# Attention with nine places for key tiles in place of eight, and one buffer for the copies of output and sums

## The diff under test

The ring has nine places: eight in `pt` as before and a ninth in `pt_last`, at 196 KB. For room there, the copies of output and sums share one buffer at 194 KB, each waiting for the other's store; a buffer of stage E moves by 2 KB. The wait and index expressions follow the new ring size, and the first write to the ninth place waits for stage A's stores.

```diff
-RING = 8
+RING = 9
-    pt = m.sb("pt", [P, RING, GH, TB], 114 * KB)
+    pt = m.sb("pt", [P, RING - 1, GH, TB], 114 * KB)
+    pt_last = m.sb("pt_last", [P, GH, TB], 196 * KB)
-    o_sb, d_sb = (m.sb(n, [P, TB], at * KB) for n, at in (("o_sb", 194), ("d_sb", 202)))
+    o_sb = d_sb = m.sb("od_sb", [P, TB], 194 * KB)
+    def tile(u, kt):
+
+        at = (NK * u + kt) % RING
+        return pt_last[:] if at == RING - 1 else pt[:, at, :, :]
         act.wait_ge(pv_done, NK * u + RING - 1)
         act.wait_ge(o_stored, 16 * (u + 1))
+        act.wait_ge(d_out, 16 * (u + 1))
         act.activation(o_sb[:], ps_o[:, 0, :], ACT.Copy).then_inc(o_read, 1)
     def read_denominators(act, u):
         act.wait_ge(d_ps, u + 1 + 1)
         act.wait_ge(d_out, 16 * (u + 1))
+        act.wait_ge(o_stored, 16 * (u + 2))
         act.activation(d_sb[:], ps_s[:, SUMS_AT % LEAD, :], ACT.Copy).then_inc(d_read, 1)
+
+    assert (NK * UNITS + 1) % RING == 0
...
+                if u == 0 and kt == RING - 1:
+                    stage_a["stored"](act, NB * NJ - 1)
-                    act.activation(pt[:, kt % RING, h, :], ps_s[:, score_place(i) % LEAD, :], ACT.Exp,
+                    act.activation(tile(u, kt)[:, h, :], ps_s[:, score_place(i) % LEAD, :], ACT.Exp,
-        pool.tensor_tensor(acc[u % 2][:], acc[u % 2][:], pt[:, (2 * n + 3) % RING, :, :], ALU.add).then_inc(pool_added, 1)
+        pool.tensor_tensor(acc[u % 2][:], acc[u % 2][:], tile(u, 2 * n + 3), ALU.add).then_inc(pool_added, 1)
-            pool.dma_start(pt[:, kt % RING, :, :], pt[:, (kt - 1) % RING, :, :], accum_op=ALU.add).then_inc(pair_in[g % 2], 16)
+            pool.dma_start(tile(u, kt), tile(u, kt - 1), accum_op=ALU.add).then_inc(pair_in[g % 2], 16)
-                                             pt[:, n % RING, h, :], start=n == 0, stop=n == NK - 1)
+                                             tile(u, n)[:, h, :], start=n == 0, stop=n == NK - 1)
-    h_hi = [m.sb(f"h_hi{s}", [P, KT, TB], at * KB, F32R) for s, at in enumerate((58, 194))]
+    h_hi = [m.sb(f"h_hi{s}", [P, KT, TB], at * KB, F32R) for s, at in enumerate((58, 196))]
-            b["slot_free"](act, UNITS, n)
+            b["slot_free"](act, UNITS, n + 1)
```

More of the change, by code:

```diff
@@ L899, in first_pair @@
             pool.wait_ge(d_ps, u + 1)
-            pool.tensor_tensor(acc[u % 2][:], pt[:, 0, :, :], pt[:, 1, :, :], ALU.add).then_inc(pool_added, 1 if u else 2)
+            pool.tensor_tensor(acc[u % 2][:], tile(u, 0), tile(u, 1), ALU.add).then_inc(pool_added, 1 if u else 2)
         def fold_pair(u, n):
```

## What the kernel has to compute

```python
tp = _swiglu(time_emb @ w_t1 + b_t1) @ w_t2 + b_t2
shift1, scale1, shift2, scale2 = jnp.split(tp, 4, axis=-1)
h = _rmsnorm(x, g1) * (1.0 + scale1[:, None, :]) + shift1[:, None, :]
x = x + _mha(h, w_qkv, b_qkv, w_ao, b_ao, n_head)       # rotary embedding, softmax(q k / sqrt(32)) v
h = _rmsnorm(x, g2) * (1.0 + scale2[:, None, :]) + shift2[:, None, :]
x = x + _ffn(h, w_fc, b_fc, w_fo, b_fo)                 # a * silu(gate), 512 -> 2 x 2048 -> 512
```

## Baseline

| what | value |
|---|---|
| median of 3 runs | 3174.51 us (3170.92 to 3187.06) |
| the profiled execution's own time | 3184.58 us |
| its span in the profile | 3182.5 us |
| busy share of the span: TensorE, VectorE, ScalarE, GpSimd | 96%, 58%, 49%, 53% |
| mean DMA rate | 145 GB/s |
| chain that ended last: TensorE, GpSimd, DMA, issue | 40%, 28%, 20%, 8% |
| granted TensorE clock, mean | 0.979 |

### Its profile

How to read it: one execution, slowest core, us unless ns; L and a number is a source line. 1 busy time by engine, 2 the same in 40 slices (tenths; PEclk the granted TensorE clock), 3 DMA queues, 4 the chain that set the end, 5 groups by cost and what they waited for, 6 DMA issues and landing times.

```text
span 3182.5 us, 39621 instructions
## 1 busy us (share of the span) xinstructions
PE 3057.4 (96%) x14977; PEld 2050.7 (64%) x14977; DVE 1859.4 (58%) x2970; ACT 1548.0 (49%) x2837; POOL 1679.6 (53%) x718
## 2 busy tenths in 40 slices
PE   7989999999999999999999999799999999999999
PEld 5767655545555555555555554578888888888887
DVE  4668677877878787878878874643333333222222
ACT  4333366766767676767767766432222222111111
POOL 4654578888888888888888888521212200000000
PEclk9999999999999999999999999899999999999999
DMA  6765498898998989989899888532222201121110
GB/s 238 226 180 159 135 194 187 183 198 165 204 191 181 199 182 196 190 179 203 181 199 191 191 198 175 143 112 80 80 80 80 73 20 40 67 84 61 53 53 27
DMA packets 172325, 460.07 MB, mean 145 GB/s; under 512 B 24020, under 2 KB 57896, under 8 KB 140200
## 3 DMA queue, kind: packets, MB, share of 16 engines
q0 software_dynamic: 32256, 234.90, 37.1%
q1 hardware_dynamic: 139352, 221.60, 23.5%
q10 hardware_dynamic: 528, 1.05, 0.1%
HBM read 141.86 MB, written 80.74 MB: 70 GB/s over the span
## 4 chain that ended last, share of the span: by engine, by line
PE 40%; POOL 28%; DMA 20%; issue 8%; DVE 2%; ACT 1%; SPq 0%; POOLq 0%; DVEq 0%; ACTq 0%
POOL b_acc L883 20%; DMA b_pt<-b_pt 19%; PE e_g L1557 11%; PE e_a L1557 11%; PE e_y L1568 10%; POOL b_acc L900 4%; PE e_p L1502 2%; POOL a_q_lo L366 2%; PE a_qk L561 1%; POOL a_yq L359 1%; PE b_s L990 1%; PE b_o L1038 1%; PE a_tv L583 1%; POOL b_pt L906 1%; PE e_y L1502 0%
## 5 line engine op out<-in xcount | busy, mean ns | idle before, releaser
L922 DVE TENSOR_REDUCE b_mpart<-b_m 128x1 f32<-128x512 f32 x1960 | 1200.1, 679 | 331.9 <-PE b_m L974 331.6
L869 ACT ACTIVATE b_pt<-b_s 128x512 f32<-128x512 f32 x2048 | 1089.2, 602 | 427.0 <-PE b_s L990 365.5
L883 POOL TENSOR_TENSOR b_acc<-b_acc,b_pt 128x2048 f32<-128x2048 f32 x224 | 1044.9, 4665 | 227.1 <-DMA b_pt<-b_pt 226.4
L990 PE MATMUL b_s<-b_qs,b_ks 98*128 98x512 f32 x2048 | 859.2, 422 | 52.8 <-ACT b_pt L869 38.9
L974 PE MATMUL b_m<-b_ks,b_qs 96*128 96x512 f32 x1960 | 759.6, 407 | 0.0
L990 PEld LDWEIGHTS b_s<-b_qs,b_ks 98*128 98x128 f32 x2048 | 392.3, 192 | 384.8 <-issue 190.5
L1038 PE MATMUL b_o<-b_pt,b_vg 128*32 128x512 f32 x4096 | 511.0, 618 | 0.1
L974 PEld LDWEIGHTS b_m<-b_ks,b_qs 96*128 96x128 f32 x1960 | 374.8, 191 | 125.6 <-DVE b_mpart L922 55.1
L1437 DVE SCALAR_TENSOR_TENSOR e_u_lo_f<-e_a,keep_chan,e_u_lo_f 128x512 f32<-128x512 f32 x128 | 96.1, 750 | 544.1 <-PE e_a L1557 544.0
L1557 PE MATMUL e_g<-e_h_hi,e_w 128*128 128x512 f32 x1024 | 338.8, 392 | 13.7 <-DVE e_h_lo L1381 8.1
L1557 PE MATMUL e_a<-e_h_hi,e_w 128*128 128x512 f32 x1024 | 338.0, 391 | 0.0
(11 more groups left out here) (144 smaller groups left out, 2959.7 us busy)
## 6 DMA issues: line engine op xcount, KB each, us to landing
b_pt<-b_pt POOLq DMA_DIRECT2D x224, 1024.0 KB, 8.5
scratch_qk_hi<-a_q_hi SPq DMA_DIRECT2D x64, 256.0 KB
scratch_qk_lo<-a_q_lo SPq DMA_DIRECT2D x64, 256.0 KB
b_qs<-scratch_qk_hi SPq DMA_DIRECT2D x64, 256.0 KB, 6.6
b_ks<-scratch_qk_hi SPq DMA_DIRECT2D x28, 512.0 KB, 6.5
scratch_v<-a_vsb SPq DMA_DIRECT2D x32, 256.0 KB, 2.7
b_qs<-scratch_qk_lo SPq DMA_DIRECT2D x32, 256.0 KB, 9.2
b_vg<-scratch_v SPq DMA_DIRECT2D x16, 512.0 KB, 5.6
```

The source lines that it names most:

```text
L869: act.activation(pt[:, kt % RING, h, :], ps_s[:, score_place(i) % LEAD, :], ACT.Exp, scale=SCALE).then_inc(p_ready, 1)
L883: pool.tensor_tensor(acc[u % 2][:], acc[u % 2][:], pt[:, (2 * n + 3) % RING, :, :], ALU.add).then_inc(pool_added, 1)
L922: dve.tensor_reduce(mpart[n % 2][:, i // 4, i % 4:i % 4 + 1], ps_m[:, at, :], AX.X, ALU.max).then_inc(max_done, 1)
L990: pe.matmul(ps_s[:, place % LEAD, :], ks[n // NJ % 2][0:QR, h, kt * P:(kt + 1) * P], qs[n % 4][0:QR, h, :], start=True, stop=True).then_in ...
```

## Measured

Change in run time: -0.38%.

The changed kernel takes 3168.12 us against 3180.40 us for the kernel before (medians of 20 runs each). The ratio is 0.9962, 95% interval 0.9947 to 0.9976: about 12 us less. The profiled execution took 3172.68 us, with a span of 3170.5 us; the granted TensorE clock was 0.983, against 0.979. From the first to the last of GpSimd's adds of key tiles 0 and 1, attention takes 1557.9 us where it took 1572.6, so the gain lies there.

A forecast was written before the change was run, and what follows sets the result against it. The prediction took GpSimd and its DMA folds to bound attention, with DMA engines and TensorE close to their limits. Half of a 43.9 us ceiling, about 22 us, off 3,174.5 gave 3,152 us, range 3,124 to 3,180.

The forecast's parts named there:

- The limit: In attention, some 1,640 of 3,182 us: GpSimd and its DMA folds bind, about 43 us of work in a unit of about 51.
- What ScalarE's waits are worth: In attention: the ninth place can remove ScalarE's waits for GpSimd and folds, 29.3 + 11.0 us in 1,400, about 47 over 1,640.
- The path that the prediction drew from them: In attention: ScalarE's stalls make TensorE late, and GpSimd then waits for products, the same time seen again, at most 43.9 us.
- The ceiling: In attention: the most the ninth place can gain is GpSimd's idle time ahead of fold issues, waiting for products, 43.9 us.
- The half that is kept: In attention: earlier folds meet nearly full DMA engines and partly wait longer to land; half the gain stays, about 22 us.
- The shared buffer: Copies of output and sums in attention: sharing one buffer should cost nothing, as each store ends before the other copy.
- The strongest way to the other side: Output's store delayed in full DMA engines holds the sums' copy: 1 us in 31 units, no gain, 3,205 us; slower by over 0.5%: 0.08.

The follow-up runs named there:

- run 32: Not a follow-up run: the words say that TensorE had run 32 matmuls in 5 us at a granted clock of 1.00.

## Looking back

### Why the direction was right and the size too large

**The limit.** The prediction took GpSimd and its folds (the DMAs that add one key tile onto another) for the limit of attention, with TensorE close behind. That holds. With folds of half the bytes the kernel took 3126.56 us against 3177.7, and TensorE then set the pace at 48.7 us a unit of 512 queries, against 50.7. TensorE's busy time, 197 of 200 us, does not tell this slack. The Trainium skill says in Perfetto Trace Analysis, section Identifying the Most-Contended Engine, that the busy share of matmuls is no good measure of how near TensorE is to its roofline. The trace agrees: from 1,464 to 1,491 busy us in 1,500 is 1.8%, while the pace rose by 4%.

**What ScalarE's waits are worth.** The prediction said that the ninth place would remove ScalarE's waits for added and folded places, 40.3 us in 1,400. This step failed: they rose to 65.0 us. ScalarE and TensorE are faster than GpSimd with its folds, so they run ahead until the ring is full, with nine places as with eight, and wait there. Their sum is therefore no measure of a gain. The path that the prediction drew from them is in the traces all the same: ScalarE waited 3.05 us for a place, TensorE 2.47 us for ScalarE, its granted clock then stood at 0.51, and GpSimd waited for products behind that. The ninth place did not end such stalls; it let products be far enough ahead that a stall no longer reached GpSimd.

**The ceiling: the term that was mis-sized.** The prediction set it at 43.9 us, all of GpSimd's waits for products. Of these, 18.5 us lie in the first unit and at the end of attention, where the place did not help; the changed kernel still shows 19.0 there and none in between. Only 25.4 us were to be had, and 12 were measured where half of 43.9, or 22, was forecast. Even 25.4 is one execution's figure: the profiled executions of the kernel with only the copy buffer shared, and of the one with nine places but ScalarE held to the waits of eight, show 9 and 14 us between the ends, at the times of the kernel before.

**The half that is kept.** That half of 25.4 us, 13, comes near the measured 12 is luck: the share was a guess, and the reason given for it, that earlier folds meet DMA engines that are nearly full, is not borne out. The landing of a fold stayed at 8.5 us in the median. When one fold more was issued ahead of each add, the engines took it, the waits for folds fell from 240 to 2.8 us and the kernel to 3148.56 us, 20 below the changed one. A busy share of 0.92 was read as nearly full. Perfetto Trace Analysis of the Trainium skill, same section, warns that with 16 DMA engines occupancy misleads; the trace agrees, 0.93 and a faster kernel. What the traces suggest in its place: GpSimd issues a fold and only then waits for the one before, which flies all the while. A wait for products ahead of the issue is partly spent on a landing that would have been waited for anyway, so removing it lengthens the other wait: 226.4 became 240.2 us while 43.9 became 19.0. This is argued and not shown. The kernels with the lead of eight places, the kernel before among them, show 226 to 241 us of waits for folds, and 270 to 275 us of both waits against 259 in the changed kernel, but one single wait of 12 us in the last unit is in the 274 of the shared buffer alone. How the 12 us divide between the waits is open.

**The shared buffer.** It was taken to be free, and nothing speaks against it: with it alone the kernel stood at a ratio of 1.000 (0.9978 to 1.0022), with no wait for a store. The strongest way to the other side, 3,205 us, rested on such waits.

**The main cause of the outcome.** The 12 us come from the one tile of lead that ScalarE and TensorE gained: with the nine places in place but ScalarE held to the waits of eight, the ratio was 1.001 (0.9993 to 1.0027). The lead has products ready when GpSimd comes to issue a fold; the changed kernel's trace has no wait for products between the ends, where the one before has 25.4 us. The gain is small because the loop that sets the pace is left as it was. GpSimd may issue the next fold only after an add, and that add waits for the fold two issues back, so with two folds in flight a landing and an add pass for every two pairs. An estimate from the measured 8.5 us to land and 4.6 us for an add gives (8.5 + 4.6) / 2 = 6.6 us a pair, against 4.6 + 0.9 = 5.5 us of work: about 7 us of waiting in a unit of seven folds, where 226.4 us over 32 units is 7.1. The same estimate gives 4.8 us a pair for three folds in flight, (9.9 + 4.6) / 3, and for half folds, (4.9 + 4.6) / 2, both below the work, and there the waits for folds were 2.8 and 5.2 us.

### What to carry to other kernels

Before a ring is lengthened, ask which side is slower: a place more helps only where the slower side waits for the faster, and only in the steady part, so leave out the waits at the start and the end before you sum them. Where the slower side waits for a transfer that it issued itself, look at the order of its issues and waits first: compare landing plus work, divided by the transfers in flight, with the work alone. One issue moved ahead gave 20 us here on top of the 12 of the ninth place. The sum of the faster side's waits at a full ring is no gain in store; a single one matters when it makes that side late for the slower one.

### What the runs showed of the hardware

- DMA engines at 0.91 busy still took a third accumulating transfer of 1 MB in flight: its landing grew from 8.5 to 9.9 us in the median, less than in step with the number in flight, and the rate over attention rose from 192 to 197 GB/s.
- Small transfers pay for it: the 8 KB stores of the low parts of the maxima landed in 2.2 us with folds of half the bytes, 4.9 and 3.9 with two whole folds in flight (kernel before and changed kernel) and 6.9 with three.
- A fold of 512 KB landed in 4.9 us and one of 1 MB in 8.5, both with up to two in flight. In stretches with 0.94 of the DMA engines busy the 1 MB one took 9.0 us, with 0.83 busy 7.6.
- After a pause of 2.47 us TensorE's granted clock was 0.51 over the next 5 us and 0.81 over the 5 after that; it ran 15 matmuls in the first of them where it had run 32 at 1.00.
